# Lower pixels in the mixing banks, the convolution in the pixel bank, and the projection last in the slot

### What is the reference?

```python
x = x + conv3x3(sign(group_norm(x)), sign(weight))        # layer 0
h = einsum('oc,bchw->bohw', w_in, group_norm(x))          # layer 1: 64 -> 256 channels
h = irfft2(rfft2(patches_8x8(h)) * fft_params)            # a gain per channel and frequency
h = depthwise_conv3x3(h, w_dw)
x1, x2 = split(h, 2, axis=1)
x = x + einsum('oc,bchw->bohw', w_out, gelu(x1) * x2)
```

### Which lines change?

Three moves in the slot.

The lower pixels of a strip (q = 1) go to the two banks of `mixed_h`, one for each half of the channels, once ScalarE has copied the second mixing out of them; the next mixing waits until they are copied. The second half does so only in slots with a convolution. The convolution goes to `fresh` instead of `side`, with semaphores of its own, and the projection is put behind it, on TensorE and in ScalarE's list. GpSimd's list keeps its order.

```diff
@@ -154,7 +154,7 @@
     for t in range(N + 3):
         work = side_work(t)
         for name, there in (("M", "mean" in work), ("S0", "spread_mean" in work), ("S1", "spread" in work),
-                            ("T", "step" in work), ("D", "step" in work), ("P", t >= 4), ("C", "conv" in work)):
+                            ("T", "step" in work), ("D", "step" in work), ("P", t >= 4)):
             if there:
                 order.append((t, name))
     return {use: n + 1 for n, use in enumerate(order)}
@@ -190,7 +190,7 @@
         gate = sb("gate", [128, CHUNK])
         second = sb("second", [128, PS, W])
         product = sb("product", [128, PS, W])
-        from_side = sb("from_side", [128, BANK])
+        from_fresh = sb("from_fresh", [128, BANK])
         projected = sb("projected", [128, BANK])
         turned = sb("turned", [128, PAIRS, 128])
         zeros = sb("zeros", [128, 1, 1])
@@ -231,6 +231,15 @@
         side = ctx.enter_context(nc.psum_tensor("side", [128, BANK], F32))
         first_bank = [sums[i // 2][:, 4 * (i % 2):4 * (i % 2) + 4, :].rearrange("p r w -> p (r w)") for i in range(4)]
         last_bank = [fresh[:, :, :].rearrange("p r w -> p (r w)"), mixed_h[:, 0].rearrange("p a b -> p (a b)")]
+        mixed_bank = [mixed_h[:, p].rearrange("p a b -> p (a b)").rearrange("p (r w) -> p r w", w=W) for p in range(2)]
+        def pixel_bank(n, q, c):
+            if q and FIRST_FRAMES <= n + 1 < LAST and (c == 0 or "conv" in side_work(n + 1)):
+                return mixed_bank[c]
+            return fresh[:, :, :]
 
         mixed_sums = mixed_h[:, :, :, :].rearrange("p a b c -> p (a b c)").rearrange("p (y x) -> p y x", x=W)
 
@@ -266,6 +275,8 @@
         first_x1 = sem("first_x1")
         side_full = sem("side_full")
         side_free = sem("side_free")
+        conv_full = sem("conv_full")
+        conv_kept = sem("conv_kept")
         x1_done = sem("x1_done")
         result_done = sem("result_done")
         moments_done = sem("moments_done")
@@ -482,9 +493,9 @@
                 pool.wait_ge(side_free, USES[n + 4, "P"])
                 nc.gpsimd.tensor_tensor(flat(strip_x(n)), projected[:, :], flat(strip_x(n)), ALU.add).then_inc(result_done, 1)
 
-            def conv_part(m, t):
-                pool.wait_ge(side_free, USES[t, "C"])
-                nc.gpsimd.tensor_tensor(flat(strip_x(m)), from_side[:, :], flat(strip_x(m)), ALU.add).then_inc(x1_done, 1)
+            def conv_part(m):
+                pool.wait_ge(conv_kept, m - FIRST_CONVS + 1)
+                nc.gpsimd.tensor_tensor(flat(strip_x(m)), from_fresh[:, :], flat(strip_x(m)), ALU.add).then_inc(x1_done, 1)
 
             spread_part(0, USES[-1, "S1"])
             for t in range(N - 1):
@@ -502,7 +513,7 @@
                 if t >= FIRST_FRAMES:
                     frame(t, 1)
                 if "conv" in work:
-                    conv_part(work["conv"], t)
+                    conv_part(work["conv"])
             join(TAIL - 1)
             gate_part(TAIL - 1)
             frame(LAST, 0)
@@ -570,14 +581,14 @@
                     if m < FIRST_CONVS:
                         act.wait_ge(first_full, m + 1)
                     else:
-                        act.wait_ge(side_full, USES[m - CONV_LEAD, "C"])
+                        act.wait_ge(conv_full, m - FIRST_CONVS + 1)
                 nc.scalar.activation(signs[:, 1 + PS * k:1 + PS * k + PS, 1:W + 1], group_x(g),
                                      ACT.Sign, bias=neg_mean[:, 0:1]).then_inc(signed, 1)
 
-            def keep_conv(m, t):
-                act.wait_ge(side_full, USES[t, "C"])
+            def keep_conv(m):
+                act.wait_ge(conv_full, m - FIRST_CONVS + 1)
                 act.wait_ge(x1_done, m - FIRST_CONVS)
-                nc.scalar.copy(from_side[:, :], side[:, :]).then_inc(side_free, 1)
+                nc.scalar.copy(from_fresh[:, :], flat(fresh[:, :, :])).then_inc(conv_kept, 1)
 
             def keep_turned(use):
                 act.wait_ge(side_full, use)
@@ -603,7 +614,7 @@
                 nc.scalar.copy(copied_h[:, u % 2].rearrange("p a b -> p (a b)"),
                                mixed_h[:, :, :, :].rearrange("p a b c -> p (a b c)")).then_inc(copied, 1)
 
-            def keep_pixels(n, q, c, bank=fresh[:, :, :]):
+            def keep_pixels(n, q, c, bank=None):
                 act.wait_ge(fresh_full, 4 * n + 2 * q + c + 1)
 
                 if c == 0 and n - RING + q >= TAIL:
@@ -611,7 +622,7 @@
                 else:
                     act.wait_ge(tapped, taps_done(n - RING + q, c))
                 top = 1 + PS * (n % RING) + 4 * q
-                nc.scalar.copy(plane[:, c, top:top + 4, 1:W + 1], bank).then_inc(kept, 1)
+                nc.scalar.copy(plane[:, c, top:top + 4, 1:W + 1], pixel_bank(n, q, c) if bank is None else bank).then_inc(kept, 1)
 
             def pad_top(n):
                 act.wait_ge(kept, 4 * n)
@@ -726,14 +737,14 @@
                     keep_spectrum(work["step"], USES[t, "D"])
                 if real(t - 1):
                     keep_pixels(t - 1, 1, 0)
+                if real(t - 1):
+                    keep_pixels(t - 1, 1, 1)
+                if "conv" in work:
+                    keep_conv(work["conv"])
                 if real(t - 4):
                     keep_projection(t - 4)
-                if real(t - 1):
-                    keep_pixels(t - 1, 1, 1)
                 if real(t) and t and t % RING == 0:
                     pad_top(t)
-                if "conv" in work:
-                    keep_conv(work["conv"], t)
                 for g in work.get("stats", ()):
                     stat_part(g)
                 if "sign" in work:
@@ -835,6 +846,9 @@
                 if q == 0:
 
                     pe.wait_ge(spectrum_kept, n + 1)
+                if q == 0 and FIRST_FRAMES <= n - 1:
+                    pe.wait_ge(kept, 4 * (n - 2) + (4 if "conv" in side_work(n - 1) else 3))
                 if u - 1 < 2 * FIRST_FRAMES:
                     pe.wait_ge(framed, u)
                 elif q:
@@ -845,14 +859,24 @@
                                                 w_in_sb[64 * p:64 * p + 64, :], start=True, stop=True)
                 last.then_inc(mixed, 1)
 
-            def pixels(n, q, c, bank=fresh):
+            def pixels(n, q, c, bank=None):
                 u = 2 * n + q
                 if c == 0 and u == 2 * LAST + 1:
                     pe.wait_ge(last_framed, 1)
                 elif c == 0:
                     pe.wait_ge(framed, u + 1)
-
-                pe.wait_ge(kept, 4 * n + 2 * q + c - (1 if n == LAST and q + c else 0))
+                if bank is None:
+                    bank = pixel_bank(n, q, c)
+                if q and FIRST_FRAMES <= n + 1 < LAST:
+                    pe.wait_ge(copied, 2 * (n + 1 - FIRST_FRAMES) + 2)
+                    if c and "conv" not in side_work(n + 1):
+                        pe.wait_ge(kept, 4 * n + 2)
+                elif q + c == 0 and FIRST_FRAMES <= n < LAST and "conv" in side_work(n):
+                    pe.wait_ge(conv_kept, n + CONV_LEAD - FIRST_CONVS + 1)
+                else:
+                    pe.wait_ge(kept, 4 * n + 2 * q + c - (1 if n == LAST and q + c else 0))
                 for r in range(4):
                     last = nc.tensor.matmul(bank[:, r, :], filtered[:, u % UNITS, 2 * (r % 2) + r // 2, HID * c:HID * c + HID],
                                             to_pixels, start=True, stop=True)
@@ -994,13 +1018,13 @@
                     pixels(t - 1, 1, 0)
                 if 0 < t < FIRST_FRAMES:
                     first_conv(CONV_LEAD + t)
-                if real(t - 4):
-                    project(t - 4)
                 if real(t - 1):
                     pixels(t - 1, 1, 1)
                 if "conv" in work:
-                    side_bank(USES[t, "C"])
-                    conv(side[:, :], work["conv"]).then_inc(side_full, 1)
+                    pe.wait_ge(kept, 4 * (t - 1) + 2)
+                    conv(fresh[:, :, :].rearrange("p r w -> p (r w)"), work["conv"]).then_inc(conv_full, 1)
+                if real(t - 4):
+                    project(t - 4)
             side_rows = side[:, :].rearrange("p (r w) -> p r w", w=W)
             mix(LAST, 0)
             pixels(LAST - 1, 0, 0)
```

### Where does the old version spend its time?

How to read it: one execution, slowest core, us unless ns; L and a number is a source line. 1 busy time by engine, 2 the same in 40 slices (tenths; PEclk the granted TensorE clock), 3 DMA queues, 4 the chain that set the end, 5 groups by cost and what they waited for, 6 DMA issues and landing times.

```text
span 930.8 us, 18524 instructions; the slowest of 8 cores (927.4 to 930.8 us)
## 1 busy us (share of the span) xinstructions
PE 894.1 (96%) x6831; PEld 529.9 (57%) x6831; DVE 822.7 (88%) x760; ACT 700.2 (75%) x1027; POOL 718.4 (77%) x376
## 2 busy tenths in 40 slices
PE   1989999999999999999999999999999999999997
PEld 0346655655655655655566566656666666666641
DVE  0664999999998999999999999999998989898997
ACT  4746788788778788878778777887778777777761
POOL 0001588889888889889889988998889888888875
PEclk9999999999999999999999999999999999999998
DMA  9918678777878877767888998877788888888764
GB/s 196 218 27 186 131 165 187 173 173 157 177 166 186 179 164 174 170 149 179 189 201 193 202 201 196 190 171 183 173 198 189 199 191 203 192 194 200 179 153 105
DMA packets 130397, 164.29 MB, mean 177 GB/s; under 512 B 18740, under 2 KB 101252, under 8 KB 130308
## 3 DMA queue, kind: packets, MB, share of 16 engines
q1 hardware_dynamic: 130020, 162.99, 78.8%
q10 hardware_dynamic: 288, 0.13, 0.0%
HBM read 25.96 MB, written 16.78 MB: 46 GB/s over the span
## 4 chain that ended last, share of the span: by engine, by line
PE 84%; DVE 5%; SPq 4%; DMA 3%; ACT 2%; issue 2%; POOL 1%; DVEq 0%; ACTq 0%; POOLq 0%
PE fresh L857 26%; PE sums L872 21%; PE mixed_h L844 13%; PE side L904 6%; PE side L829 6%; PE side L811 3%; DVE sums L1080 3%; PE side L823 3%; PE side L803 3%; DMA band<-plane 2%; PE sums L803 1%; SPq L392 1%; PE sums L811 1%; SPq L362 1%; SPq L360 1%
## 5 line engine op out<-in xcount | busy, mean ns | idle before, releaser
L1080 DVE SCALAR_TENSOR_TENSOR sums<-plane,w_dw_sb,sums 128x1024 f32<-128x1024 f32 (+1 forms) x506 | 594.1, 1210 | 51.6 <-ACT sums L641 44.8
L463 POOL TENSOR_TENSOR filtered<-copied_h,gains 128x1024 f32<-128x1024 f32 x121 | 287.1, 2373 | 34.7 <-ACT copied_h L603 31.0
L857 PEld LDWEIGHTS fresh<-sq,filtered 128*128 128x128 f32 x2032 | 245.8, 191 | 96.6 <-ACT plane L614 49.9
L857 PE MATMUL fresh<-sq,filtered 128*128 128x128 f32 x2032 | 292.3, 287 | 1.0 <-ACT plane L614 1.0
L872 PE MATMUL sums<-band,diagonals 96*32 96x512 f32 (+2 forms) x2064 | 228.3, 582 | 2.6 <-DMA band<-plane 2.2
L614 ACT COPY plane<-fresh 128x512 f32<-128x512 f32 x254 | 149.5, 589 | 43.6 <-PE fresh L857 39.2
L479 POOL TENSOR_TENSOR gate<-second,gate 128x1024 f32<-128x1024 f32 x63 | 149.1, 2367 | 9.3 <-ACT gate L661 0.8
L483 POOL TENSOR_TENSOR X<-projected,X 128x512 f32<-128x512 f32 x62 | 79.7, 1286 | 97.0 <-ACT projected L673 97.0
L470 POOL TENSOR_TENSOR second<-product,second 128x1024 f32<-128x1024 f32 x63 | 150.5, 2390 | 2.9 <-DVE second L1080 2.9
L844 PE MATMUL mixed_h<-w_in_sb,spectra 64*128 64x256 f32 x1024 | 145.2, 402 | 2.0 <-ACT spectra L597 1.1
L603 ACT COPY copied_h<-mixed_h 128x1024 f32<-128x1024 f32 x121 | 121.5, 1004 | 31.8 <-PE mixed_h L844 31.7
(11 more groups left out here) (100 smaller groups left out, 711.2 us busy)
## 6 DMA issues: line engine op xcount, KB each, us to landing
band<-plane SPq DMA_DIRECT2D x756, 130.0 KB, 2.5
band<-plane SPq DMA_DIRECT2D x136, 129.8 KB, 2.4
X<-in_x SPq DMA_DIRECT2D x64, 256.0 KB, 5.4
result<-X SPq DMA_DIRECT2D x126, 128.0 KB, 2.5
stat_x<-in_x SPq DMA_DIRECT2D x32, 256.0 KB, 5.9
X<-plane SPq DMA_DIRECT2D x12, 130.0 KB, 2.5
filtered<-in_w SPq DMA_DIRECT2D x1, 288.0 KB, 6.3
sq<-in_square SPq DMA_DIRECT2D x2, 64.0 KB, 6.7
```

The source lines that it names most:

```text
L463: nc.gpsimd.tensor_tensor(filtered[:, u % UNITS, :, :], copied_h[:, u % 2, :, :], gains[:, :].unsqueeze(1).broadcast_to([128, 4, 2 * HID]) ...
L857: last = nc.tensor.matmul(bank[:, r, :], filtered[:, u % UNITS, 2 * (r % 2) + r // 2, HID * c:HID * c + HID], to_pixels, start=True, stop= ...
L1080: nc.vector.scalar_tensor_tensor(out=goes, in0=window(n, c, tap, row, rows), scalar=w_dw_sb[:, c, tap:tap + 1], in1=there, op0=ALU.mult, o ...
```

### How fast was the old version?

| | us |
|---|---|
| median of 3 runs | 932.61 (932.36 to 982.65) |
| profiled execution | 932.6 |
| its span (slowest core, core 1) | 930.8 |
| spans of the 8 cores | 927.4 to 930.8 |

### Faster or slower?

The edit cost 4.4% of the run time.

| | us |
|---|---|
| before, median of 4 runs | 933.36 |
| after, median of 4 runs | 974.55 (lowest 973.88) |
| after / before | 1.0443, 95% interval 1.0419 to 1.0466 |
| span of the slowest core, before and after | 930.8 and 972.1 |

All 8 cores agree (969.1 to 972.1 us) at a granted clock of 0.997 to 0.998, so no clock explains it.

The account below looks back on a forecast made before the run. TensorE, busy 96%, was taken to bound the slots at 13.73 us; a circle of waits of about 14.67 us would exceed that by 0.94 us in 41 or so convolution slots, 38 us in all, giving 970 us (952 to 984).

Parts of the forecast that it names:

- the circle: Waits through GpSimd, ScalarE and TensorE: about 14.67 us once round, 0.94 us over the slot, in 41 or so convolution slots.
- the product waited for the join before: ScalarE's product already waited for GpSimd's join in the kernel before: 23.0 us, 24 times.
- the 97.0 us given as all of GpSimd's idle time: GpSimd, said to be hidden beneath TensorE, stands idle 97.0 us in all, mostly waiting for the kept projection.
- the slot that the circle was set against: A slot with a convolution in the kernel before, residual to residual: 13.73 us (403.81 to 417.54).
- what the new order saves on TensorE: Reordering the four pieces from lower pixels to next mixing on TensorE saves perhaps 0.1 us, an estimate.
- the 17 later slots: Slots without the convolution's 1.3 us on GpSimd and 1.5 us on TensorE: under 12 us once round, staying as they were.
- The other outcome that it weighed: Lower pixels do not wait for ScalarE's second copy; only TensorE's shorter sequence remains: about 926 us; chance within 2%: 0.14.
- The rival: Posed with the experiments: new bank waits of lower pixels, next mixing and convolution cost the time themselves; no chance given.

### Why was the prediction right, and where its terms were off?

The forecast was 970 us (952 to 984), slower by 4%; measured were 974.55 us, slower by 4.4%. The main cause is the one that it named: a circle of waits through GpSimd, ScalarE and TensorE, 14.6 us long, became the slot. The projection, put behind the convolution, delays GpSimd's residual (its addition of the projection to x). GpSimd's list then delays the second scaling, the convolution's addition and the join; the product on ScalarE waits for the join and holds up the second copy of what is mixed; the lower pixels on TensorE wait for that copy, as they write its banks, and hold up the projection of the next slot, and so the next residual. TensorE's idle time in the 41 slots with a convolution rose from 1.3 to 46.4 us, 39.2 of it that wait for the copy; without the circle the same work fits into 13.4 us a slot. Three kernels show it: with the residual moved to the end of GpSimd's slot, and nothing else changed, 14.6 us became 13.4 in most slots with a convolution and the kernel took about 922 us (0.9884 of before); with the projection put back and the bank moves kept, 927.5 us; with the second copy moved ahead of the product, 932.2 us, the mean slot with a convolution being 13.6 us after 14.6.

Point by point:

- Right: the circle, put at 14.67 us from durations of the kernel before. In the changed kernel it measured 14.63 us in the slot from 421.05 to 435.68 us and 14.6 in most. From the residual's start to the product 7.25 us were forecast and 7.27 measured (421.05 to 428.32); from there to the lower pixels 2.16 and 2.20; from the lower pixels to the next mixing 4.47 and 4.38 (430.52 to 434.90); the projection's tail, its copy and the hand-overs 0.79 and 0.78.
- Misread, without effect on the sum: that the product waited for the join before was read from 24 waits (23.0 us), but 17 of them (17.5 us) lay in the later slots, which have no convolution; in the 41 slots that paid there were 5, of 3.2 us. And the 97.0 us given as all of GpSimd's idle time are its waits for the projection's copy alone; it was idle 212 us of the span (930.8 - 718.4).
- Mis-sized: the slot that the circle was set against. One slot of the kernel before, near 410 us, was taken for all 41, at 13.73 us. The mean was 13.64, as 15 of the last 17 take about 13.3 to 13.6 us. So each slot lost 1.00 us on average and not 0.94, 41.1 us in all and not 38. A circle takes most where the slot was shortest.
- Mis-sized: what the new order saves on TensorE was put at 0.1 us a slot. Where no circle bound, the usual slot fell by 0.3: from 13.73 to 13.42 us with a convolution (residual moved to the end), and from 12.31 to 12.01 in the best later slots of the changed kernel. The circle hides it.
- Wrong: the 17 later slots, without a convolution, were to stay as they were. The circle is too short to bind there, as forecast (TensorE never waits for the copy), and the best slots fell to 12.01 us, but others rose to 12.3 to 13.5, mean 12.53 after 12.35, 3.1 us in all. In these slots the taps on TensorE wait 7.3 us, 8 times, for the DMA copies of the rows that they read (`band`), where the trace of before has no such wait in that stretch. The late projection is not needed for it: with the projection put back the later slots took 12.46 us on average. Why those copies are late was not tested.
- Luck, of a few us: the start and the end, of which the forecast said nothing, came out 3.0 us shorter (161.6 to 158.7 us), which cancels the 3.1 us of the later slots. So the whole span lengthened by 41.3 us, close to what the slots with a convolution alone lost.
- The other outcome that it weighed, no slower at about 926 us, needed the lower pixels not to wait for the copy. They did wait: 39.2 us in 35 recorded waits.

The rival, that the new waits on the banks cost the time, is refuted: with all of them kept the kernel took about 922 us (residual moved) and 927.5 us (projection put back). The opposite kernel, without the bank moves and with the projection last, closed a longer circle of 16.8 us a slot and took 1117.6 us in its one run, some 36 us of which came on top of that circle, most of it at a lower granted clock.

### What carries over to other kernels?

Before an operation is moved later on a full engine, follow its result round: who consumes it, what stands behind that consumer in its engine's list, and whether that comes back to the operation one slot on. Add the durations once round; if the sum exceeds the slot, it is the new slot, however idle the engines are: here 14.6 us, with the fullest engine busy 91%. And the cheapest cut may lie on another engine: here one swap in GpSimd's list, with the moved projection left where it was, turned 4.4% slower into 1.2% faster.

### What did the runs show of the hardware?

In the kernel before with the projection alone moved behind the convolution (1117.6 us, one run), TensorE had gaps at every group of lower pixels, and its granted clock was not steady: a mean of 0.99 from 113 to 400 us, 0.92 from 400 to 640, 0.88 from 640 to 840, 1.00 from 840 to 1069. The timeline of TensorE in one slot:

```profile
667.25 1.13 PE L857 MATMUL fresh<-sq,filtered 128*128 128x128 f32 x8 [1.85 <-ACT plane L614]
669.06 1.85 PE L857 MATMUL fresh<-sq,filtered 128*128 128x128 f32 x8 [0.68 <-ACT plane L614]
670.70 1.49 PE L803 MATMUL side<-signs,w_conv 128*128 128x512 bf16 x3
```

At 667.25 us TensorE came out of 1.85 us of idle time and worked 1.13 us, and after another 0.68 us of idle time its next group of pixels took 1.85 us instead of 1.16, the convolution's first three matmuls 1.49 instead of 0.81: the granted clock from 669.06 to 672.10 us was 0.55, the lower level (1.2 GHz) in place of 2.4 for most of it. The Trainium skill, page "TensorE: Matmul & The Clock Gate", Part 1, says that the clock follows how busy TensorE has been; the trace agrees, with 0.998 over the span in the changed kernel, where the gap at the lower pixels is 1.4 us at most. Which gap is enough was not tested: near 416 us the same two gaps were 1.45 and 0.68 us and the next group of pixels took 1.16 us, and near 212 us, behind 1.44 and 0.68 us, it took 2.08. In the slots where the clock fell, the waits cost time twice: 18 to 20 us a slot in place of 16.8.
